# Self attention in a fused decoder layer: heads turned one by one ahead of the values products, without zero products between the turns, and the first two maxima head by head

## The chip, the cores and the metric

The kernel runs on the 8 cores of one Trainium2 chip. The cores do not talk to each other. Each has its own engines (TensorE for matrix products, VectorE, ScalarE, GpSimd, SyncE for transfers), which run their own instruction queues and wait for each other through semaphores. The metric is the device time in microseconds of the slowest core. TensorE, VectorE, ScalarE and GpSimd are PE, DVE, ACT and POOL in the rows of the profile; PEld is TensorE's loading of weights.

## What is computed

A decoder layer with layer norms ahead of its three parts: causal self attention with 8 heads of 16 and a head-wise geometric term, cross attention on 1601 context rows, and a mixture of 8 experts with a shared one. x is (4, 256, 128). The change lies in the self attention:

```
qkv = (x @ w_qkv).reshape(B, T, 3, H, hd)            # layer-normed x, H = 8, hd = 16
q, k, v = ... (B, H, T, hd)
scores = jnp.einsum('bhqd,bhkd->bhqk', q, k) * scale
scores = jnp.where(causal[None, None], scores, -jnp.inf)
scores = scores + head_scales[None, :, None, None] * geo   # geo: outer product of projections of q and k
attn = jax.nn.softmax(scores, axis=-1)
out = jnp.einsum('bhqk,bhkd->bqhd', attn, v).reshape(B, T, C)
x = x + out @ w_out
x = x + cross_attention(layernorm(x), ctx)
x = x + experts(layernorm(x))
```

## The kernel before

Each core computes one half (128 rows, on the partitions) of one batch entry. Keys and values of the self attention are those of all 256 rows, so each core computes them for both halves. All data are float32; masks and the zero products are bfloat16. Every engine's program is written out by hand in one block, so the order of each queue is the order of the code, and everything else is waits on semaphores.

The self attention goes through the heads in the order `ORDER` = 0, 2, 4, 6, 1, 3, 5, 7. A number n below counts in this order.

- TensorE (`score_head`, L406) computes the scores of a head, 128 queries by 256 keys, into one bank of PSUM (`score(h)`; even heads in the four banks of `scores`, odd ones in those of `upper`). A head's queries and keys lie on a strip of 32 partitions, so four heads of different strips run side by side. The mask is written into the bank first by a product (`mask`, L366).
- VectorE takes the negated row maximum of two heads at a time (`max_two`, L757) into `nmax`, once `score_filled` says that both are there.
- ScalarE takes the exponential of a head with that maximum as bias and sums it up on the way (L636) into `probs` and `den1`, and counts `probs_ready`.
- TensorE turns a head's 128x256 probabilities by two transposes (`turn_head`, L436) into a bank of `scores` whose own head is finished. `turned_bank` names three banks that take two heads each; heads 6 and 7 of the order go to two half banks, `last_bank`.
- VectorE copies the turned pairs to `probsT` in SBUF (`keep_two`, L763), ScalarE the last two heads (L610).
- TensorE multiplies by the values (`sum_heads`, L448), in tiles of 32 columns: four products, each in two passes and so eight records, for a pair of heads. They add up in `heads_bank`.
- VectorE then computes the reciprocals of the sums (L775, L776), which TensorE turns (L470) and ScalarE copies, prepares centred weights of the next stage (L782 to L793), and multiplies sums and reciprocals into `oT` (L796). TensorE takes it in L497 for the first residual sum; VectorE adds it to x (L801), ScalarE sums the squares (L615), GpSimd takes the power -1/2 (L320), and TensorE turns the result (L508). In between, it computes values of the cross attention (`context_values`, L481).

`fill` (L411) issues n products of zeros, 128x128 in bfloat16, into the unused half of a bank. Nobody reads them. `WARM_SCORES` and `WARM_TURNS` hold how many stand where; before the scores, 38 more stand at the start of the program (`WARM_START`, L359).

Of the kernel before, what the change touches and what calls it, by code (L numbers as in the profile page):

```python
# [17 lines left out]
ALU = mybir.AluOpType  # L18
ACT = mybir.ActivationFunctionType
X = mybir.AxisListType.X  # L20
# [27 lines left out]

WARM_SCORES = 10
WARM_TURNS = [5, 6, 4]  # L50
W = 2 * D
# [28 lines left out]
def decoder_half(nc, x_pack, xT, key_pack, qv_pack, cross_pack, ctxT, ffn_pack, down_b, expert_w, out):  # L80
    with ExitStack() as st:
# [270 lines left out]
        def _(pe):  # L352
# [51 lines left out]
            def score_head(h):  # L404
                rows = slice(h // 2 * W, (h // 2 + 1) * W)
                return mm(score(h), q[rows, h % 2, :], k[rows, :], start=False, stop=True)  # L406
# [8 lines left out]
            pe.wait_ge(q_ready, 1)  # L415
            score_head(0)
            score_head(2).then_inc(score_filled, 1)
# [15 lines left out]
            def turn_head(n, bank, at):  # L433
                pe.wait_ge(probs_ready, n + 1)
                for t in range(2):
                    last = tr(bank[:, at + t * P:at + (t + 1) * P], probs[:, ORDER[n], t * P:(t + 1) * P],  # L436
                              ident[:])
                return last

            def turn_two(n):  # L440
                turn_head(2 * n, turned_bank[n], 0)
                turn_head(2 * n + 1, turned_bank[n], T).then_inc(probs_turned, 1)

# [11 lines left out]

            turn_two(0)
            fill(turned_bank[1], WARM_TURNS[0])

            turn_two(1)
            sum_two(0)  # L460
            fill(turned_bank[2], WARM_TURNS[1])
            turn_two(2)
            sum_two(1)
            for n in range(2):
                turn_head(6 + n, last_bank[n], 0).then_inc(probs_turned, 1)
            sum_two(2)
            fill(bank_of(upper, 3), WARM_TURNS[2])

# [137 lines left out]
        def _(act):  # L606
# [27 lines left out]
            for n, h in enumerate(ORDER):  # L634
                act.wait_ge(max_ready, n // 2 + 1)
                a.activation(probs[:, h, :], score(h), ACT.Exp, bias=nmax[:, n:n + 1],  # L636
                             accum_out=den1[:, h:h + 1]).then_inc(probs_ready, 1)
# [72 lines left out]
        def _(dve):  # L710
# [44 lines left out]
            def max_two(n):  # L755
                dve.wait_ge(score_filled, n + 1)
                d.tensor_reduce(nmax[:, 2 * n:2 * n + 2], two_scores(n), X, ALU.max, negate=True  # L757
                                ).then_inc(max_ready, 1)
# [6 lines left out]

            max_two(0)
            max_two(1)
# [222 lines left out]
```

## Time and profile before

| | us |
|---|---|
| time before, median of 3 runs | 51.82 (51.72 to 51.87) |
| time of the profiled execution | 51.89 |
| its span, from the first to the last instruction, slowest core | 50.1 |
| spans of the 8 cores | 49.1 to 50.1 |
| mean granted TensorE clock of the cores | 0.99 to 1.0 |
| TensorE busy | 44.8 (89% of the span) |
| VectorE busy | 28.1 (56%) |
| ScalarE busy | 26.1 (52%) |
| GpSimd busy | 5.8 (12%) |

The rows quoted further down are of the slowest core. Times are counted from the start of its span. The busy time of TensorE contains zero products, and the ends of its records are modelled: of two products that follow each other without a gap the first record ends after the second one has begun. So what a product takes in a row of them is the distance of two starts, and not the length of a record. A row of the timeline gives the start of a run of equal records, the time from there to the end of the last one, and in brackets how long the engine sat idle before it and who ended that.

### The profile page before, as it was taken

The numbers are of one execution on the slowest core, as the hardware profiler recorded it, in microseconds if no ns is written. First come the engines' busy times: TensorE is split into PE (matmuls) and PEld (weight loads), VectorE is DVE, ScalarE is ACT, GpSimd is POOL, SyncE is SP. The second block draws the span as 40 slices with busy tenths as digits, with TensorE's granted clock in tenths as the row PEclk, the third lists the DMA queues.
The fourth block names the chain that finished last, engine by engine and source line by source line (L and its number), as shares of the span: only waits on it lengthen the run. The fifth ranks groups of instructions, "written<-read, shape, count | busy, mean of one in ns | idle before, by whom it ended". The sixth has DMA issues, their size and how long they took to land.

```text
span 50.1 us, 1069 instructions; the slowest of 8 cores (49.1 to 50.1 us)
## 1 busy us (share of the span) xinstructions
PE 44.8 (89%) x386; PEld 38.9 (78%) x386; DVE 28.1 (56%) x95; ACT 26.1 (52%) x86; POOL 5.8 (12%) x19
## 2 busy tenths in 40 slices
PE   2999999999999999999999929999999999999500
PEld 2999497478677799944999719999999999999300
DVE  0921837399759940428987452607898535318330
ACT  0901132479925229546978732399955954772000
POOL 4700280000000004000000031290000000000000
PEclk9999999999999999999999999999999999999999
DMA  0279989999899989997721000000000000000001
GB/s 0 10 247 265 271 240 257 277 314 334 294 304 366 392 314 334 334 303 211 199 110 31 0 0 0 0 7 0 0 0 0 0 0 0 0 13 0 0 0 52
DMA packets 1669, 6.86 MB, mean 137 GB/s; under 512 B 320, under 2 KB 960, under 8 KB 1280
## 3 DMA queue, kind: packets, MB, share of 16 engines
q1 hardware_dynamic: 1520, 6.60, 44.3%
q10 hardware_dynamic: 144, 0.20, 1.1%
q8 instruction: 3, 0.05, 0.4%
q14 instruction: 2, 0.02, 0.1%
HBM read 6.73 MB, written 0.07 MB: 136 GB/s over the span
## 4 chain that ended last, share of the span: by engine, by line
PE 80%; DVE 12%; issue 2%; ACT 1%; DVEq 0%
PE scores L572 17%; PE upper L587 16%; PE upper L359 9%; PE scores L516 5%; DVE nmax L757 5%; PE scores L448 5%; PE scores L481 4%; PE scores L538 4%; PE upper L526 3%; PE upper L538 2%; PE scores L436 2%; PE scores L366 2%; PE upper L481 2%; PE scores L406 1%; DVE probsT L763 1%
## 5 line engine op out<-in xcount | busy, mean ns | idle before, releaser
L706 ACT ACTIVATE hid<-scores,ffn_in 128x128 f32<-128x128 f32 x32 | 8.9, 374 | 3.1 <-PE scores L572 3.1
L587 PE MATMUL upper<-expert_in,hid 128*128 128x128 f32 x72 | 9.2, 275 | 0.0
L587 PEld LDWEIGHTS upper<-expert_in,hid 128*128 128x128 f32 x72 | 8.6, 192 | 0.0
L572 PE MATMUL scores<-x3T,expert_in 128*128 128x128 f32 x64 | 8.4, 276 | 0.0
L572 PEld LDWEIGHTS scores<-x3T,expert_in 128*128 128x128 f32 x64 | 7.7, 192 | 0.0
L359 PE MATMUL upper<-zeros 128*128 128x128 bf16 x40 | 4.5, 309 | 1.0 <-DVE zeros L720 1.0
L899 DVE SCALAR_TENSOR_TENSOR acc<-upper,mix,acc 128x128 f32<-128x128 f32 x8 | 2.8, 351 | 4.0 <-PE upper L587 3.9
L359 PEld LDWEIGHTS upper<-zeros 128*128 128x128 bf16 x40 | 4.2, 146 | 1.0 <-DVE zeros L720 1.0
L320 POOL TENSOR_TENSOR rstd<-var_eps,minus_half 128x1 f32<-128x1 f32 (+1 forms) x3 | 1.8, 606 | 24.9 <-ACT squares L615 21.5
L813 DVE TENSOR_REDUCE run_nmax<-scores 128x1 f32<-128x512 f32 (+2 forms) x4 | 2.2, 572 | 1.5 <-PE scores L516 1.5
L516 PE MATMUL scores<-cT,qx 128*128 128x512 f32 (+2 forms) x8 | 2.9, 499 | 0.0
L481 PE MATMUL scores<-wv,cT 65*128 65x129 f32 x18 | 2.7, 275 | 0.0
L436 PE MATMUL scores<-ident,probs 128*128 128x128 f32 x16 | 2.6, 281 | 0.0
L895 DVE SCALAR_TENSOR_TENSOR acc<-down_b_in,mix,acc 128x128 f32<-128x128 f32 x7 | 2.5, 352 | 0.2
L763 DVE COPY probsT<-scores 128x512 f32<-128x512 f32 x3 | 2.1, 688 | 0.9 <-PE scores L436 0.9
L448 PE MATMUL scores<-probsT,v 128*32 128x128 f32 x32 | 2.5, 279 | 0.1
L516 PEld LDWEIGHTS scores<-cT,qx 128*128 128x128 f32 x8 | 1.4, 190 | 1.2 <-issue 1.0
L481 PEld LDWEIGHTS scores<-wv,cT 65*128 65x128 f32 x18 | 2.4, 194 | 0.0
L636 ACT ACTIVATE probs<-scores,nmax 128x256 f32<-128x256 f32 x4 | 1.8, 472 | 0.9 <-DVE nmax L757 0.9
L538 PE MATMUL scores<-vx,cprobsT 128*128 128x129 f32 x16 | 2.1, 274 | 0.0
L448 PEld LDWEIGHTS scores<-probsT,v 128*32 128x32 f32 x32 | 1.5, 109 | 0.7 <-issue 0.3
L526 PE MATMUL upper<-ident,cprobs 128*128 128x128 f32 (+1 forms) x13 | 2.0, 279 | 0.0
(159 smaller groups left out, 75.2 us busy)
## 6 DMA issues: line engine op xcount, KB each, us to landing
expert_in<-expert_w SPq DMA_DIRECT2D x3, 1536.0 KB, 15.7
down_b_in<-down_b SPq DMA_DIRECT2D x1, 576.0 KB, 21.7
cT<-ctxT SPq DMA_DIRECT2D x1, 400.2 KB, 7.0
cross_in<-cross_pack SPq DMA_DIRECT2D x1, 384.0 KB, 5.3
key_in<-key_pack ACTq DMA_DIRECT2D x1, 192.5 KB, 4.3
qv_in<-qv_pack SPq DMA_DIRECT2D x1, 129.0 KB, 3.8
x_in<-x_pack SPq DMA_DIRECT2D x1, 128.5 KB, 4.1
xT_in<-xT SPq DMA_DIRECT2D x1, 128.0 KB, 4.1
```

The lines of the kernel that those rows point to most:

```text
L359: mm(prod[:, 0:P], zeros[:], zeros[:], start=True, stop=True)
L436: last = tr(bank[:, at + t * P:at + (t + 1) * P], probs[:, ORDER[n], t * P:(t + 1) * P], ident[:])
L448: last = mm(heads_bank[rows, :], head_values(t, h), probsT[:, h, t * P:(t + 1) * P], start=(h % 2 == 0 and t == 0), stop=(h % 2 == 1 and t ...
L481: last = mm(vx_bank[group][0:m, at:at + V], cT[0:KD + 1, j * P:j * P + m], wv[:], start=True, stop=True)
L516: mm(run_scores(i), qx[:], cT[:, lo:hi], start=True, stop=True).then_inc(cscore_filled, 1)
L526: last = tr(bank[0:m, n * P:(n + 1) * P], cprobs[:, j * P:j * P + m], ident[:])
L538: product = mm(bank, cprobsT[0:m, j, :], vx[0:m, j, :], start=(j == first), stop=(j == last))
L572: last = mm(scores[:, at:at + P], up_in(e, i), x3T[:] if e else x3cT[:], start=True, stop=True)
L587: last = mm(bank, hid[:, e % 4, i, :], down_in(e, i), start=(i == 0), stop=(e < E and i == IT - 1))
L706: a.activation(hid[:, e % 4, i, :], scores[:, at:at + P] if e else pre[:, i, :], ACT.Gelu, bias=ff("up_b")[:, e * IT + i:e * IT + i + 1]). ...
L763: d.tensor_copy(probsT[:, a:b + 1:b - a, :], turned_bank[n][:].rearrange("p (a k) -> p a k", a=2)).then_inc(probsT_ready[n], 1)
L899: last = d.scalar_tensor_tensor(out=acc[:], in0=down_bank[e % 3][:, 0:C], scalar=mix[:, e:e + 1], in1=acc[:], op0=ALU.mult, op1=ALU.add)
```

## The change

Three things are changed.

1. `WARM_SCORES` is 3 in place of 10, and `WARM_TURNS`, with 5, 6 and 4 zero products, is gone.
2. TensorE turns the first six heads one after the other, and only then multiplies by the values of the first pair. The turns of the last two heads stand one ahead of the second pair's products and one ahead of the third's.
3. VectorE takes the maxima of the first two heads one by one, each as soon as its own scores are counted; the other six stay in pairs. ScalarE's wait for a maximum counts accordingly.

```
-WARM_SCORES = 10
-WARM_TURNS = [5, 6, 4]
+WARM_SCORES = 3
...
-            score_head(0)
+            score_head(0).then_inc(score_filled, 1)
             score_head(2).then_inc(score_filled, 1)
             score_head(4)
             score_head(6).then_inc(score_filled, 1)
...
-            def turn_two(n):
-                turn_head(2 * n, turned_bank[n], 0)
-                turn_head(2 * n + 1, turned_bank[n], T).then_inc(probs_turned, 1)
+            def turned(n):
+
+                one, half = divmod(n, 2)
+                if one == PAIRS - 1:
+                    turn_head(n, last_bank[half], 0).then_inc(probs_turned, 1)
+                else:
+                    last = turn_head(n, turned_bank[one], half * T)
+                    if half:
+                        last.then_inc(probs_turned, 1)
...
-            turn_two(0)
-            fill(turned_bank[1], WARM_TURNS[0])
-
-            turn_two(1)
+
+            for n in range(6):
+                turned(n)
             sum_two(0)
-            fill(turned_bank[2], WARM_TURNS[1])
-            turn_two(2)
+            turned(6)
             sum_two(1)
-            for n in range(2):
-                turn_head(6 + n, last_bank[n], 0).then_inc(probs_turned, 1)
+            turned(7)
             sum_two(2)
-            fill(bank_of(upper, 3), WARM_TURNS[2])
...
-                act.wait_ge(max_ready, n // 2 + 1)
+
+                act.wait_ge(max_ready, n + 1 if n < 2 else n // 2 + 2)
...
             def max_two(n):
-                dve.wait_ge(score_filled, n + 1)
+                dve.wait_ge(score_filled, n + 2)
...
-            max_two(0)
+            for n in range(2):
+                dve.wait_ge(score_filled, n + 1)
+                d.tensor_reduce(nmax[:, n:n + 1], score(ORDER[n]), X, ALU.max, negate=True).then_inc(max_ready, 1)
             max_two(1)
```

TensorE's queue from the last scores (`upper<-k,q`) to the last product with the values (`scores<-probsT,v`), before; `ident,probs` are the turns, two transposes a head, and `zeros` the zero products:

```order
L406 MATMUL upper<-k,q 128x256 x4
L411 MATMUL upper<-zeros 128x128 x10
L436 MATMUL scores<-ident,probs 128x128 x4
L411 MATMUL scores<-zeros 128x128 x5
L436 MATMUL scores<-ident,probs 128x128 x4
L448 MATMUL scores<-probsT,v 32x128 x4
L411 MATMUL scores<-zeros 128x128 x6
L436 MATMUL scores<-ident,probs 128x128 x4
L448 MATMUL scores<-probsT,v 32x128 x4
L436 MATMUL scores<-ident,probs 128x128 x4
L448 MATMUL scores<-probsT,v 32x128 x4
L411 MATMUL upper<-zeros 128x128 x4
```

The same stretch of TensorE's queue in the changed kernel:

```order
L405 MATMUL upper<-k,q 128x256 x4
L410 MATMUL upper<-zeros 128x128 x3
L435 MATMUL scores<-ident,probs 128x128 x12
L453 MATMUL scores<-probsT,v 32x128 x4
L435 MATMUL scores<-ident,probs 128x128 x2
L453 MATMUL scores<-probsT,v 32x128 x4
L435 MATMUL scores<-ident,probs 128x128 x2
L453 MATMUL scores<-probsT,v 32x128 x4
```

All six turns of the first three pairs now stand ahead of the first products with the values, the last two heads' turns are parted by the second pair's products, and of 25 zero products three are left. Behind these rows stand, in both, the transpose of the reciprocals and the last four products with the values.

VectorE's queue from the queries and keys to its last maximum, before:

```order
L748 SCALAR_TENSOR_TENSOR q<-upper,qv_in,rstdT 128x128 x2
L753 TENSOR_TENSOR k<-upper,rstdT 128x128 x2
L757 TENSOR_REDUCE nmax<-scores 128x2 x2
L757 TENSOR_REDUCE nmax<-upper 128x2 x2
L763 COPY probsT<-scores 128x2x256 x3
```

And in the changed kernel:

```order
L750 SCALAR_TENSOR_TENSOR q<-upper,qv_in,rstdT 128x128 x2
L755 TENSOR_TENSOR k<-upper,rstdT 128x128 x2
L770 TENSOR_REDUCE nmax<-scores 128x1 x2
L759 TENSOR_REDUCE nmax<-scores 128x2
L759 TENSOR_REDUCE nmax<-upper 128x2 x2
L765 COPY probsT<-scores 128x2x256 x3
```

The first of the four reductions over two heads has become two over one head, so that VectorE has one instruction more ahead of its copies.

## Rows read from the trace of the kernel before

**Rows 1.** The page's first line: span, instructions, cores.

```profile
span 50.1 us, 1069 instructions; the slowest of 8 cores (49.1 to 50.1 us)
```

**Rows 2.** Chain that ended last, in order of time: start us, us, what.

```profile
0.99 4.23 PE upper L359 x38
...
9.62 2.55 DVE nmax L757 x4
...
12.82 0.63 PE scores L448 x8
```

**Rows 3.** Timeline, VectorE: start us, us, instruction, idle before.

```profile
9.62 1.29 DVE L757 TENSOR_REDUCE nmax<-scores 128x2 f32<-128x512 f32 x2 [0.80 <-PE scores L406]
10.83 1.34 DVE L757 TENSOR_REDUCE nmax<-upper 128x2 f32<-128x512 f32 x2
12.08 1.42 DVE L763 COPY probsT<-scores 128x512 f32<-128x512 f32 x2
14.37 0.69 DVE L763 COPY probsT<-scores 128x512 f32<-128x512 f32 x1 [0.87 <-PE scores L436]
...
17.43 0.28 DVE L796 TENSOR_TENSOR oT<-scores,rdenT 128x128 f32<-128x128 f32 x1
```

**Rows 4.** Timeline, ScalarE's exponentials and the weight load that waits for one.

```profile
10.35 0.47 ACT L636 ACTIVATE probs<-scores,nmax 128x256 f32<-128x256 f32 x1 [0.85 <-DVE nmax L757]
...
12.33 0.20 PEld L436 LDWEIGHTS scores<-ident,probs 128*128 128x128 f32 x2 [0.18 <-ACT probs L636]
...
12.61 0.49 ACT L636 ACTIVATE probs<-upper,nmax 128x256 f32<-128x256 f32 x1
...
12.96 0.23 ACT L636 ACTIVATION_READ_ACCUMULATOR probs<-upper,nmax 128x1 f32 x1
```

**Rows 5.** Timeline, TensorE's products, from the last scores to L497.

```profile
10.71 0.73 PE L411 MATMUL upper<-zeros 128*128 128x128 bf16 x10
11.28 0.61 PE L436 MATMUL scores<-ident,probs 128*128 128x128 f32 x4
...
12.00 0.77 PE L436 MATMUL scores<-ident,probs 128*128 128x128 f32 x4
12.82 0.63 PE L448 MATMUL scores<-probsT,v 128*32 128x128 f32 x8
13.38 0.51 PE L411 MATMUL scores<-zeros 128*128 128x128 bf16 x6
13.73 0.61 PE L436 MATMUL scores<-ident,probs 128*128 128x128 f32 x4
14.27 0.63 PE L448 MATMUL scores<-probsT,v 128*32 128x128 f32 x8
14.83 0.66 PE L436 MATMUL scores<-ident,probs 128*128 128x128 f32 x4
15.41 0.63 PE L448 MATMUL scores<-probsT,v 128*32 128x128 f32 x8
...
16.21 0.28 PE L470 MATMUL upper<-ident,rden_wide 128*128 128x128 f32 x1
16.42 0.64 PE L448 MATMUL scores<-probsT,v 128*32 128x128 f32 x8
...
17.31 0.61 PE L481 MATMUL scores<-wv,cT 65*128 65x129 f32 x4
17.86 0.46 PE L497 MATMUL scores<-wout,oT 128*128 128x129 f32 x2
```

**Rows 6.** Groups by line and shape, VectorE: busy us, mean ns, idle before.

```profile
L813 DVE TENSOR_REDUCE run_nmax<-scores 128x1 f32<-128x384 f32 x1 | 0.6, 558 | 0.0
...
L813 DVE TENSOR_REDUCE run_nmax<-scores 128x1 f32<-128x193 f32 x1 | 0.3, 348 | 0.0
```

**Rows 7.** Timeline, GpSimd's power and the transpose that follows it.

```profile
19.24 0.55 POOL L320 TENSOR_TENSOR rstd<-var_eps,minus_half 128x1 f32<-128x1 f32 x1 [11.63 <-ACT squares L615]
...
19.84 0.13 PEld L508 LDWEIGHTS upper<-ident,rstd 128*128 128x128 f32 x1
```

**Rows 8.** Busy time by stretch: stretch, us, busy by engine, clock, DMA.

```profile
28.70:31.30 2.60, 1.61 (x13) 1.41 (x12) 0.93 (x3) 0.66 (x3) 0.55 (x1) 1.00 0.00 0
```

## Prediction

> **What bounds the kernel now.** I read four views, in this order. The page gives the frame: on the slowest core the span is 50.1 us, and all times below are of this core [rows 1]. The chain of waits says what that busy time is worth near the change: from 9.62 us the end of the program hangs for 2.55 us on VectorE's four row maxima, then on the first copy of turned probabilities, and from 12.82 us on TensorE without a break [rows 2]. So from 12.82 us on, what stands in TensorE's queue counts in full, zero products too, as long as the other engines keep ahead. The timelines of VectorE, ScalarE and TensorE then say when each head becomes available. A maximum over two heads takes 0.69 us and the next starts 0.60 us after it (9.62, then the pair from 10.83) [rows 3]. ScalarE waits for the first until 10.35, then does a head every 0.45 us (10.35 to 12.61 are five heads), and a head is complete, with its sum read out, 0.56 to 0.58 us after its start (12.61 to 12.96 + 0.23) [rows 4]. TensorE does not follow that rhythm: head 5 (the sixth) is complete at 13.19, but its turn ends at 13.73 + 0.61 = 14.34, because one sum and six zero products stand ahead of it [rows 4, 5]. That 0.9 us of lateness is what the change can win.
>
> **Maxima head by head.** Two maxima of 128x256 replace one of 128x512. The trace of before has no 128x256 reduction; its neighbours on the same engine take 348 ns for 193 columns and 558 ns for 384 [rows 6], and a third of the way between them gives 417 ns, 0.33 us from start to start (a reduction's successor starts 0.08 us before its end, as above). I take that; the ends of its range are 348 and 558 ns. The first still starts at 9.62: the four even heads' scores are computed side by side, each on its own strip of 32 rows, in one burst, so waiting for head 0 alone buys next to nothing. Maxima: 9.62 to 10.04, 9.95 to 10.37, then the pairs at 10.28, 10.88 and 11.49, which end at 10.97, 11.57 and 12.18. The last pair's end was 12.17 before (10.83 + 1.34), so VectorE is as late as before with its copies: the extra reduction costs it nothing, since the last pair used to be held for 0.04 us by ten zero products, of which three are left. ScalarE starts at 10.07 in place of 10.35, then 10.53, and the third at 11.01, where it waits 0.03 us for the pair's maximum; from there it is 0.25 us ahead of before. Heads are complete at 10.63, 11.10, 11.57, 12.03, 12.49, 12.93, 13.38 and 13.83.
>
> **TensorE up to the sixth head.** Ten zero products take 11.28 - 10.71 = 0.57 us [rows 5], so three end the stretch at 10.88; head 0 is complete by then. Its turn is two transposes, 0.11 us each in a row. Every later head is waited for: 0.05 us from completion (the fourth head starts at 12.61 - 2 x 0.45 = 11.71 and is complete 0.57 later, 12.28) to the weight load at 12.33 [rows 4], then 0.17 us for the first transpose after a wait (the four of the row at 12.00 end at 12.77, a record is 0.28 long as that of 16.21, so the fourth starts at 12.49 or 12.50, where the third started at 12.33) and 0.11 for the next (0.61 - 0.28 = 0.33 for the three steps between four starts at 11.28) [rows 5]. The sixth head's turn so begins at 12.98 and its second transpose at 13.15, ending 13.42. The five zero products of before between the second and third head's turns lay in a wait for ScalarE and would cost nothing here either; what counts is that no sum and none of the six behind it stand in front of the sixth head.
>
> **TensorE from there.** Before: from 14.06, the last start of the same turn (14.34 - 0.28), to 16.42, the last group of sums, 2.36 us. Now, with prices from [rows 5]: a group of sums takes 0.56 us including the change of tile size (12.82 to 13.38); two transposes between groups take 0.58 - 0.22 = 0.36 (14.83 to 15.41 are four); the transpose of the reciprocals 0.21 (16.21 to 16.42). Thus: 0.20 to the first group (14.27 - 14.06), 13.35; turn of head 6 at 13.91 (complete since 13.38); second group 14.27; turn of head 7 at 14.83 (complete since 13.83); third group 15.19; reciprocals' transpose 15.75; last group 15.96. One more group and one split turn stand behind the sixth head, and six plus four zero products (0.35 + 0.23) are gone. Against 16.42 the gain is 0.46 us. The covers hold: the copies of the first two pairs are done by 12.08 + 1.42 = 13.50 as before [rows 3], the third starts at 13.46 (0.03 to 0.04 us behind the turn, as at 14.37) and ends at 14.15, ahead of 15.19. ScalarE's copy of head 7 starts at 14.83 + 0.16 + 0.28 + 0.03 = 15.30 and, if it is as long as an exponential of the same size (0.47), ends by 15.77, 0.19 us ahead of the last group: this is the next thing to be late.
>
> **What follows on.** VectorE's third copy is early by 14.37 - 13.46 = 0.91 us, and with it the whole list behind it (reciprocals, means, centred weights, bias), which stood in front of oT: oT started at 17.43 although the sums had ended at 16.42 + 0.64 = 17.06 [rows 3, 5]. Now VectorE is free at 16.52, the sums end at 16.60, oT runs 16.64 to 16.92. The product that takes it (L497) started 0.15 us after oT's end, 0.21 us after the record ahead of it where 0.11 would do; now it is ready at 17.07 and TensorE arrives at 17.65 - 0.46 + 0.11 = 17.30: 0.56 us early. It no longer follows a wait, so its two passes lie 0.11 apart in place of 0.46 - 0.27 = 0.19, another 0.07 us. The next stage is paced by that product through x1, its squares and GpSimd's power: TensorE loads L508 at 19.84, 0.05 us after GpSimd's end at 19.24 + 0.55 [rows 7]. So the shift is carried over, 0.63 us; I take 0.61, as two-digit readings add up. From there to the end the chain is the same work with the same waits, and no load stands in it.
>
> **The sum.** The profiled execution took 51.89 us (span 50.1 and 1.8 around it): 51.89 - 0.61 = 51.28. The median of the runs is 0.07 lower: **51.2 us**. Ends: with 558 ns for the small maximum ScalarE's third head starts at 9.62 + 0.47 x 2 + 0.69 + 0.03 = 11.28 and its 0.25 us are gone: 0.36 gained, 51.5. With 348 ns the pair's maximum starts at 9.62 + 0.26 x 2 = 10.14 and the third head at 10.86 or, behind the two before it, at 10.91; 0.70 is gained, 51.1.
>
> **Rival 1, the clock: slower.** The zero products also keep TensorE running. Ten of them take 57 ns each from 10.71 us on, which is the 2.4 GHz level; at the start 38 took 4.23 us, 111 ns each, the 1.2 GHz level [rows 2, 5]. In the changed kernel the stretch from 11.1 to 13.2 us holds two transposes in every 0.45 us and no fill. If the clock falls to its lower level at the end of it, the work from 13.35 us on takes twice as long until the level rises. Should that last as long as those 38 products did, 4.23 us, it costs half of it, 2.1 us, so 51.2 + 2.1 = **53.3**. For it: TensorE has not been as thinly loaded for 2 us anywhere ahead of this place. Against it: from 28.70 to 31.30 TensorE is busy for only 1.61 of 2.60 us, around two waits, and the granted clock stays at 1.00 [rows 8]. It decides from the first core on that falls, as the slowest core is the time. 10%. The Trainium skill speaks against this change here: its page "TensorE: Matmul & The Clock Gate", section "A second HAM failure mode: psum-queue depth-cycling", tells of a kernel in which short idle times between groups of products made the clock swing between its levels. By that rule the time would be that of this rival; the trace's row at 28.70 does not bear it out, and nothing in it shows a fall before the end.
>
> **Rival 2, no gain.** The small maximum costs as much as the large one (0.69, 0.60 to the next), because a fixed part weighs more than the neighbours let see. ScalarE's third head then starts at 9.62 + 1.20 + 0.69 + 0.03 = 11.54, 0.28 us later than before; the last sums come at 15.96 + (11.54 - 11.01) = 16.49, and only the closed gap at L497 is left: **51.8**, no difference. Against it: 348 ns at 193 columns. 6%.
>
> **Rival 3, half a gain.** The shift is lost in part behind the last sums: ScalarE's copy of head 7 late by more than its 0.19 us, or GpSimd's chain not following L497's second pass; worth 0.1 to 0.3 of the 0.61: **51.55**. 8%.
>
> **How the numbers follow.** Forecast with its own range 51.1 to 51.5: 71%. More than that, below 51.1: 5%. Rivals 1, 2, 3: 10, 6 and 8%. A change of 0.3% is 0.16 us, about what a measurement of this kernel can tell from none: faster than 51.66 is 71 + 5 + 7 = 83%, within it 7%, slower 10%. The range 51.0 to 51.6 leaves out rivals 1 and 2 and a little on either side.
>
> **What would show it.** On a core whose first scores start at 8.87 as here: first maximum 0.42 us long; exponentials from 10.07, the third from 11.01; the sixth head's turn from 12.98; the sums start at 13.35 and the last group at 15.96; the third copy on VectorE at 13.46; L497 with no wait at 17.30; L508 at 19.22, again behind GpSimd; granted clock 1.00 and 56 ns steps of zero products after 7 us. Wrong would be a pair's maximum that waits, a turn that starts well after its head's completion, or any stretch in which transposes lie 0.21 us apart.

## The result, and the profile after

The changed kernel took **52.61 us** (median of 4 runs, 52.45 to 52.78), the kernel before, on the same chip, 51.84 us (51.72 to 51.97, 4 runs). The ratio is 1.0148 [1.0101, 1.0195]: 1.5% slower, where 51.2 us had been forecast, faster. The ratios leave out executions in which the cores of a die ran longer at a lower granted clock, and any that took over 1.5% more than the fastest of their kernel; where few are left by that, the text says how many.

The first line of the page of the changed kernel does not show a slower kernel.

```profile
span 49.5 us, 1026 instructions; the slowest of 8 cores (48.3 to 49.5 us)
```

The span of the slowest core is 0.6 us **shorter** than before [rows 1]. The profiled execution took 52.78 us, so 3.28 us lie around that span, where 51.89 - 50.1 = 1.79 us did before. The other three executions say the same: device time less the longest span of a core is 2.95, 2.89 and 3.32 us. Below this difference is called the time around the span; it is read to 0.1 us, as spans are.

**Inside the span.** VectorE's timeline of core 1, the slowest again (start us, us, instruction, idle before):

```profile
9.54 0.76 DVE L770 TENSOR_REDUCE nmax<-scores 128x1 f32<-128x256 f32 x2 [0.79 <-PE scores L405]
10.21 0.68 DVE L759 TENSOR_REDUCE nmax<-scores 128x2 f32<-128x512 f32 x1
10.81 1.28 DVE L759 TENSOR_REDUCE nmax<-upper 128x2 f32<-128x512 f32 x2
12.01 2.07 DVE L765 COPY probsT<-scores 128x512 f32<-128x512 f32 x3
...
16.72 0.29 DVE L800 TENSOR_TENSOR oT<-scores,rdenT 128x128 f32<-128x128 f32 x1 [0.19 <-PE scores L453]
```

It answers to [rows 3]. The two small maxima are there, 0.67 us from the start of the first to that of the pair behind them; the three copies follow each other without the 0.87 us of waiting that stood before the third; oT starts at 16.72 in place of 17.43, and it now waits for TensorE's sums (0.19 us), where VectorE's own list had stood in front of it. The view by line and shape of the same engine gives the size of the new reduction (busy us, mean ns, idle before):

```profile
L770 DVE TENSOR_REDUCE nmax<-scores 128x1 f32<-128x256 f32 x2 | 0.8, 419 | 0.8 <-PE scores L405 0.8
```

ScalarE's timeline, against [rows 4]: the first exponential starts 10.00 - 9.54 = 0.46 us after the first maximum (10.35 - 9.62 = 0.73 before), and five heads take 12.29 - 10.00 = 2.29 us, 0.46 us a head.

```profile
10.00 0.47 ACT L638 ACTIVATE probs<-scores,nmax 128x256 f32<-128x256 f32 x1 [0.57 <-DVE nmax L770]
...
12.29 0.48 ACT L638 ACTIVATE probs<-upper,nmax 128x256 f32<-128x256 f32 x1
12.65 0.21 ACT L638 ACTIVATION_READ_ACCUMULATOR probs<-upper,nmax 128x1 f32 x1
```

TensorE's timeline, against [rows 5]: twelve transposes of six heads in one row, then three times sums and a turn.

```profile
10.64 0.34 PE L410 MATMUL upper<-zeros 128*128 128x128 bf16 x3
10.82 2.53 PE L435 MATMUL scores<-ident,probs 128*128 128x128 f32 x12
13.28 0.63 PE L453 MATMUL scores<-probsT,v 128*32 128x128 f32 x8
13.84 0.44 PE L435 MATMUL scores<-ident,probs 128*128 128x128 f32 x2
...
15.14 0.63 PE L453 MATMUL scores<-probsT,v 128*32 128x128 f32 x8
15.70 0.33 PE L471 MATMUL upper<-ident,rden_wide 128*128 128x128 f32 x1
15.96 0.64 PE L453 MATMUL scores<-probsT,v 128*32 128x128 f32 x8
...
16.85 0.61 PE L482 MATMUL scores<-wv,cT 65*128 65x129 f32 x4
17.30 0.39 PE L498 MATMUL scores<-wout,oT 128*128 128x129 f32 x2
```

The last group of sums starts at 15.96 in place of 16.42, the product that takes oT (L498, L497 before) at 17.30 in place of 17.86. In the chain of waits the twelve transposes stand as pairs, each waited for: `10.98 0.53 PE scores L435 x4`, then a pair at 11.55, 12.00, 12.46 and 12.91 us. The clock over this stretch (columns as in [rows 8]: busy us of PE, PEld, DVE, ACT and POOL with counts, clock, DMA share, GB/s) stayed at its upper level, 2.4 GHz, with 14 products in 2.3 us. The row still counts TensorE as busy for 2.21 us of them, as the ends of its records are modelled; what was tried here is a sparse row of transposes and not an idle engine.

```profile
11.00:13.30 2.30, 2.21 (x14) 1.03 (x12) 2.29 (x4) 2.30 (x12) 0.00 (x0) 1.00 1.01 406
```

A table sets both kernels against each other, as the median over the eight cores, in us from the start of the core's first score product. It takes out that cores start a little apart.

| | first exponential | turn of the sixth head | first sums | last sums | product that takes oT | end of y |
|---|---|---|---|---|---|---|
| before | 1.47 | 5.08 | 3.95 | 7.54 | 8.99 | 39.25 |
| after | 1.19 | 4.11 | 4.47 | 7.15 | 8.49 | 38.69 |
| forecast, from 8.87 | 1.20 | 4.11 | 4.48 | 7.09 | 8.43 | 38.64 |

So the work up to y is 0.57 us shorter; 0.61 had been forecast.

**Outside the span.** Instructions themselves are loaded by DMA. The page lists that under its queues, and for the changed kernel (the profiled core) it reads

```profile
q8 instruction: 2, 0.03, 0.3%
```

The page before had three packets (q8 instruction: 3, 0.05, 0.4%). Queue 8 brings TensorE's instructions, 16 KB in a packet: in the experiments below, edits of TensorE's program alone move its third packet from 51 to 45 us, while the two on queue 14 stay at 25 to 28 and 31 to 34 us. The DMA view by stretch finds the third of before on core 1 between 43 and 46 us (it starts at 44.24 and takes 0.90 us):

```profile
DMA packets 1, 0.02 MB, mean 5 GB/s; under 512 B 0, under 2 KB 0, under 8 KB 0
## 3 DMA queue, kind: packets, MB, share of 16 engines
q8 instruction: 1, 0.02, 1.9%
```

In the changed kernel the same stretch of core 1 is empty, and the packet is found from 50 to 54 us, behind the span's end at 49.5:

```profile
DMA packets 1, 0.02 MB, mean 4 GB/s; under 512 B 0, under 2 KB 0, under 8 KB 0
## 3 DMA queue, kind: packets, MB, share of 16 engines
q8 instruction: 1, 0.02, 2.1%
```

It starts at 51.71 us and takes 1.32 us. On core 3 it starts at 51.13, on core 7 at 50.53, 2.2 us after the last instruction on each of the three; on the other five the record has no third packet at all, and whether it came there isn't known. Before, all eight cores had it between 42.8 and 44.3 us. The new suspicion is therefore that the execution doesn't end before the last block of instructions is there, that this block is now loaded only at the end, and that the 1.1 to 1.5 us more around the span are that load. The Trainium skill, page "Runtime: NRT & Kernel Launch", section "Instruction fetch mechanics", says that each engine's sequencer fetches its instructions through a DMA queue of its own, in blocks of 16 KiB, while it runs the ones before, and that crossing a block's boundary is mostly hidden. The trace agrees on the size, and in the kernel before on the hiding (around its third load, from 43 to 46 us, TensorE is busy for 3.00 of 3.00 us); the experiments ask whether it holds for the last block here.

### The profile page after: what moved, and what is told of

Same layout as the page of the kernel before. It is cut to its first block, busy times and chain, and to the rows that moved or that the text cites. A ratio compares the mean times of both kernels' runs of the same rounds, so it can differ in the third digit from the quotient of the medians.

```text
span 49.5 us, 1026 instructions; the slowest of 8 cores (48.3 to 49.5 us)
## 1 busy us (share of the span) xinstructions
PE 44.2 (89%) x364; PEld 38.1 (77%) x364; DVE 28.1 (57%) x96; ACT 26.3 (53%) x86; POOL 5.8 (12%) x19
## 3 DMA queue, kind: packets, MB, share of 16 engines
q1 hardware_dynamic: 1520, 6.60, 44.6%
## 4 chain that ended last, share of the span: by engine, by line
PE 87%; DVE 6%; issue 1%; ACT 1%; DVEq 0%
PE scores L573 17%; PE upper L588 16%; PE upper L358 9%; PE scores L435 6%; PE scores L517 5%; PE scores L453 5%; PE scores L482 4%; PE scores L539 4%; PE upper L527 3%; PE upper L539 2%; PE upper L482 2%; PE scores L365 2%; PE scores L405 1%; PE upper L405 1%; DVE q L750 1%
## 5 line engine op out<-in xcount | busy, mean ns | idle before, releaser
L435 PE MATMUL scores<-ident,probs 128*128 128x128 f32 x16 | 3.3, 298 | 0.1
L435 PEld LDWEIGHTS scores<-ident,probs 128*128 128x128 f32 x16 | 1.6, 141 | 1.5 <-ACT probs L638 1.2
```

## The experiments

The edits are few. PAD means a line at the end of TensorE's program, behind the loop that issues its last product:

```
             for e in range(EX):
                 if e + 2 < EX:
                     up(e + 2)
                 down(e)
+            fill(bank_of(scores, 0), 22)
```

These are zero products whose results nobody reads; TensorE runs them between 45.3 and 48.4 us (e1 and e3), while VectorE finishes y and it is stored, so they cost nothing inside the span. TensorE has 801 instructions in the trace before and 757 after, since 22 products with their weight loads went. "Around" is the time around the span, and "third packet" the start of TensorE's third load. Packets are recorded for one execution of each kernel, the profiled one; of the others the time around the span is known. In the experiments the kernel before ran again, 61 times in all: 1.74 to 2.35 us lie around its span, over 1.90 in 19 of them, at spans like the others'. So it too may have its last load late now and then, although the one profile of it doesn't show that.

### e1: the changed kernel, with 22 products at its end

The edit is PAD as above, on the changed kernel. The number of instructions is again that of before.

> The changed kernel with 22 zero products more at the very end of TensorE's program, behind its last product (L588 to L593), where nothing waits for them; TensorE's program so has as many instructions as before. In the trace of the changed kernel the span is 49.5 us, 0.6 shorter than before, but the time is 52.8: what lies around the span grew from 1.8 to 3.3 us, and a 16 KB packet of the instruction queue q8 that came at 44.2 us before comes at 51.7 us, after the span. Theory A (the shorter program lets TensorE's last block of instructions be loaded only after the kernel's last instruction, and the end of the execution waits for it): the packet is back inside the span, around the span 1.8 us, time 51.2 to 51.4. Theory B (the time around the span follows from the order of turns and the missing products among them, not from the program's length): span 49.5, time 52.6 as the changed kernel.

Measured: 51.30 us (51.14 to 51.42, 4 runs), 0.9881 [0.9823, 0.9938] against before. The span is 49.5 us as without PAD and the schedule of the table is the same to 0.01 us, but around it lie 1.74 to 1.82 us in place of 2.9 to 3.3. The third packet comes at 44.6 to 45.1 us on all eight cores. On core 1, from 43 to 47 us:

```profile
q8 instruction: 1, 0.02, 1.5%
```

Work was added and the kernel became 1.3 us faster. What is lost after the change is lost outside the span, and it comes back with instructions that compute nothing.

### e2: the same with 4 products

```
-            fill(bank_of(scores, 0), 22)
+            fill(bank_of(scores, 0), 4)
```

> The changed kernel with 4 zero products more at the end of TensorE's program (8 instructions). Theory A: where the block ends is not known to the instruction; the packet came after 753 of 801 TensorE instructions before, and the changed kernel has 757 in all, so 8 more should bring it into the span, near 47 us; its 1.3 us are then over at the end of the span: 51.2 to 51.5. If the block ends further on, 52.6. Theory B: 52.6.

Measured: 51.31 us (51.19 to 51.38, 4 runs), 0.9889 [0.9836, 0.9942]; around 1.78 to 1.82; third packet at 44.4 to 45.3 us on all cores. Four do as much as 22. It isn't how long the program's tail is.

### e3: the kernel before, with 22 products at its end

PAD on the kernel before: the control for what the products themselves do.

> Control: the kernel before with the same 22 zero products at the end. Theory A: its last block was loaded inside the span already, so nothing changes: 51.8, ratio within 0.3% of 1. Should a longer program help by itself (a third theory, C), it would be faster than 51.6.

Measured: 51.96 us (10 runs, 9 of them in the ratio), 0.9995 [0.9958, 1.0032]; around 1.77 to 1.90; third packet 42.6 to 45.9 us. No gain and no loss that can be told: the products themselves don't make a kernel faster.

### e4: the kernel before, its zero products taken away and nothing else

```
-WARM_SCORES = 10
-WARM_TURNS = [5, 6, 4]
+WARM_SCORES = 3
...
-            fill(turned_bank[1], WARM_TURNS[0])
...
-            fill(turned_bank[2], WARM_TURNS[1])
...
-            fill(bank_of(upper, 3), WARM_TURNS[2])
```

The order of the turns and the maxima in pairs stay as before.

> The kernel before, with three zero products ahead of the turns in place of ten and none between the turns: the first part of the change alone, the order and the maxima as before. TensorE's program is then as short as that of the changed kernel. Theory A: the packet falls after the span and the time is 3.0 to 3.3 us above the span; the span itself loses what the products cost on the path, six and four of them, 0.3 to 0.6 us, 49.5 to 49.8; time 52.5 to 53.1. Theory B (it is the new order that costs): 51.3 to 51.8.

Measured: 52.72 us (52.33 to 52.91, 4 runs), 1.013 [1.0062, 1.0199]. The work up to y is 0.36 us shorter (38.90 against 39.25), and around the span lie 2.73 to 3.21 us. The third packet comes at 50.8 to 51.9 us on cores 3, 5 and 7, at 42.0 on core 1, and is in no record of the rest. So it takes neither the new order nor the small maxima: taking the 22 products away is enough to lose the time.

### e5: the changed kernel, with a single product at its end

> The changed kernel with one zero product more (2 instructions) at the end of TensorE's program; with 8 instructions more the last load of instructions came at 44.4 to 45.3 us and the time was 51.3. Theory A says that it is a mark in the program, not the amount of work, that decides: either 51.3 with the packet near 45 us on all cores, or 52.6 with no packet inside the span, and nothing between. A theory in which the zero products at the end help in proportion (B2) gives 52.6 less a quarter of 1.3 us, 52.3.

Measured, with `fill(bank_of(scores, 0), 1)` as PAD: 51.36 us (51.19 to 51.42, 4 runs), 0.9873 [0.9806, 0.9941]; around 1.79 to 1.83; third packet at 43.9 to 45.2 us on all cores. From 43 to 46 us on core 4, the slowest:

```profile
q8 instruction: 1, 0.02, 2.0%
```

One product, two instructions, is worth 1.25 us. The load starts 0.6 to 1.2 us before that product runs (at 45.1 to 46.2 us), so it isn't the product's work that brings it. If the length of the program alone decides, then 757 instructions are too few and 759 enough; e9 tests that.

### e6: e4 with 22 products at the end

> The kernel before with three zero products ahead of the turns and none between them (first part of the change alone), and 22 at the end of TensorE's program, so that its length is as before. Theory A: 1.3 us less than the same kernel without them (52.7), 51.4 to 51.5: the time around the span is back at 1.8 us; what is left against 51.9 is the six and four products' own cost in front of the sums. Theory B: 52.7.

Measured: 51.54 us (median of 9 of 12 runs), 0.9941 [0.9897, 0.9984]; around 1.74 to 1.83 in all of its executions; third packet at 44.2 to 45.6 us; work up to y 38.89, as in e4. With the last load in its place, e4's shorter span is worth what it shows: 0.3 us.

### e7: the changed kernel, maxima in pairs again, with 22 products at the end

Besides PAD, the edit is this.

```
-            score_head(0).then_inc(score_filled, 1)
+            score_head(0)
...
-                act.wait_ge(max_ready, n + 1 if n < 2 else n // 2 + 2)
+                act.wait_ge(max_ready, n // 2 + 1)
...
-                dve.wait_ge(score_filled, n + 2)
+                dve.wait_ge(score_filled, n + 1)
...
-            for n in range(2):
-                dve.wait_ge(score_filled, n + 1)
-                d.tensor_reduce(nmax[:, n:n + 1], score(ORDER[n]), X, ALU.max, negate=True).then_inc(max_ready, 1)
+            max_two(0)
```

> The changed kernel with all maxima in pairs again and 22 zero products at the end: the order of turns without the third part of the change. By the prediction's sum the exponentials start 0.28 us later and the third head 0.25 us later, and TensorE follows them up to the sixth head, so the time is 0.25 us above the changed kernel with the same end: 51.55, and the sixth head's turn begins 0.25 us later. If the first maxima are worth nothing: 51.3.

Measured: 51.59 and 51.60 us (2 of 4 runs, too few for a ratio); around 1.77 to 1.80; third packet at 44.5 to 45.9 us. The work up to y takes 38.96 us: 0.27 more than with single maxima. Times from two executions say little by themselves; the 0.27 is the median over the eight cores' records.

### e8: the kernel before, with the first two maxima head by head

The reverse of e7's edit, on the kernel before: single maxima, turns and zero products unchanged.

> The kernel before with the first two maxima head by head and nothing else: length of TensorE's program as before. ScalarE starts 0.28 us earlier, but TensorE does not follow it, since from 12.82 us on it works without a gap behind VectorE's first copy, which comes as late as before: time 51.8 to 51.9, no difference. If the maxima were the bound in this order too: 51.6.

Measured: ratio 0.9992 [0.9942, 1.0042] (7 of 10 runs); work up to y 39.25 us, as before. ScalarE starts 0.28 us earlier and TensorE takes nothing of it, since the sixth head's turn stands behind sums and zero products as before. One thing came unasked: the profiled execution has 2.31 us around its span and not 1.8, and its third packet lies at 50.3 to 51.3 us on cores 0, 1 and 4 and at 42.5 to 43.8 on the rest. A kernel of 801 instructions can have it late too; the scatter of the kernel before itself, up to 2.35 us around the span, says that this needs no edit.

### e9: the single product earlier in the program

```
+            fill(bank_of(scores, 3), 1)
             pe.wait_ge(x2_ready, 1)
```

The changed kernel, with its 759 instructions as in e5; but the product stands ahead of TensorE's wait for x2, which ends near 28 us (it runs at 26.8 to 27.6 us; the expectation says 29).

> The changed kernel with one zero product more, not at the end but in TensorE's wait ahead of the transpose of x2 (near 29 us), where TensorE idles for half a microsecond. Theory A (only the length of TensorE's program counts): 51.3 to 51.4, the packet of the instruction queue near 45 us and 1.8 us around the span. Theory D (what helped was work at the end, behind the last product, which keeps TensorE's queue occupied while the rest finishes): 52.6.

Measured: 52.44, 51.43, 52.45 and 52.44 us; around 3.24, 2.03, 2.95 and 2.94. The three long ones lie 2% above the short one at the same spans (49.2 to 49.5), so no ratio is given. On core 1 of the profiled execution the packet is found between 50 and 54 us again:

```profile
q8 instruction: 1, 0.02, 2.0%
```

The packet is also behind the span on core 3 (51.31 us), and in no record of the other six. The same number of instructions as e5, and 2.9 us or more lie around the span in three executions of four. Length alone doesn't decide.

### e10: the changed kernel, with waits at its end

```
+            for _ in range(4):
+                pe.wait_ge(zeros_ready, 1)
```

These are four waits that are fulfilled from the start. They do no work on the array. In the trace they show as three instructions more.

> The changed kernel with four waits on a semaphore that has long been set at the end of TensorE's program: instructions of its sequencer, but no work for the array. Theory A: 51.3 to 51.4, if they are kept as instructions of their own (the trace of TensorE then has up to four more). If it takes products: 52.6.

Measured: 51.42 us (51.26 to 51.54, 4 runs), 0.9881 [0.9824, 0.9939]; around 1.74 to 1.86; third packet at 46.2 to 47.0 us on all cores, some 2 us later than in e5 but inside the span. Products are not needed, instructions near the end are. That excludes what a running array might do for the end of the program.

### e11: fewer products ahead of the turns, four at the end

```
-            score_head(7)
-            fill(bank_of(upper, odd_bank[7]), WARM_SCORES).then_inc(score_filled, 1)
+            score_head(7).then_inc(score_filled, 1)
...
+            fill(bank_of(scores, 0), 4)
```

This is the sharpest trial for the clock, the prediction's first rival: not one zero product is left ahead of the turns.

> The changed kernel without the last three zero products ahead of the turns too, and four at the end so that its length suffices. TensorE is then thinner still from 10.7 to 13.2 us. By my first rival (the clock falls when TensorE idles between the turns) this is the kernel most exposed: 52 to 53.5 and a granted clock under 1.00 in the middle. By the schedule the first turn is 0.1 to 0.2 us earlier but every later one waits for ScalarE, so 51.3, and the clock stays at 1.00 until the last product.

Measured: 51.16 us (51.08 to 51.30, 4 runs), 0.983 [0.9772, 0.9888], around 1.78 to 1.81. The third packet is at 41.3 to 44.5 us on all cores. Over the same stretch as above, on its core 5:

```profile
11.00:13.30 2.30, 2.21 (x14) 1.10 (x16) 2.19 (x5) 2.30 (x11) 0.00 (x0) 1.00 0.93 299
```

The granted clock is 1.00 and the mean over each core 0.999 to 1.000. This has the lowest median of all versions, 1.7% below before. Its work up to y is as long as that of the changed kernel (38.69), so its lead over e1 and e2 is scatter and not shown to be a gain.

### e12: the changed kernel, with ten products ahead of the turns

```
-WARM_SCORES = 3
+WARM_SCORES = 10
```

> The changed kernel with ten zero products ahead of the turns again, none between them: seven more than in the changed kernel, 14 instructions, where they stood before. Theory A: long enough, 1.8 us around the span; the products delay the first head's turn by up to 0.4 us and the second's a little, but the sixth waits for ScalarE, whose last pair of maxima is held for 0.04 us: 51.3 to 51.4.

Measured: 51.93 us (51.02 to 52.81, 10 runs); work up to y 38.68. The ratio of 0.9907 [0.9853, 0.9961] rests on the four shortest of them; of the six that it leaves out, five have 2.0 to 3.3 us around the span, the very effect in question, so it says nothing of the typical execution. Around the span lie 1.77 to 3.34 us, spread over that whole width. The third packet of the profiled execution, the shortest of the ten, is at 42.1 to 42.9 us on seven cores and at 50.3 on core 0. With seven products (14 instructions) far ahead of the end, long times around the span are rarer than in the changed kernel. They are not gone.

### e13 and e14: four and ten products in the middle

As e9, with 4 and 10 in place of 1.

> The changed kernel with four zero products more in TensorE's wait ahead of the transpose of x2 (near 29 us), eight instructions, as many as the four at the end that gave 51.3 us with the load inside the span in every run. One product at this place (e9) gave 52.4, one at the end (e5) 51.4, with the same number of instructions. Theory A1 (the length alone decides, and the edge lies between the two kernels' unseen instructions): 51.3 to 51.4, about 1.8 us around the span in every run. Theory A2 (instructions behind the last product count, others do not): 52.4 to 52.7.

> The same with ten products, 20 instructions, at the same place, where they still fit into TensorE's idle time. A1: 51.3 to 51.5 and 1.8 us around the span. A2: 52.4 to 52.7. A third outcome, A3 (length matters, but ahead of the end it only makes an early load likely, as in the kernel with ten products ahead of the turns, whose runs scatter from 1.8 to 3.3 us): single runs between 51.2 and 52.8.

Measured for e13: 52.57 us (52.09 to 52.81, 5 runs), 1.0144 [1.0091, 1.0196]; around 2.71 to 3.13; packets at 50.4 to 51.3 us on cores 1, 2 and 7, at 45.0 on core 3, and in no record of the other four. It has the 765 instructions of e2, which took 51.31 us: the number is the same and the places differ, and with them 1.26 us. All five executions are in the ratio, so this is the clean form of what e9 says.

Measured for e14: 51.69 us (median of 11, 51.18 to 52.38); around 1.76 to 2.88. The ratio of 0.9928 [0.9888, 0.9968] leaves out the three longest (52.12 to 52.38, with 2.5 to 2.9 us around spans as short as the others'), so it flatters this kernel. Third packet at 50.4 to 50.9 us on four cores, 45 on two, 40 on two. With 777 instructions it scatters as e12 does with 771.

### e15: one product in front of the last product

```
                 if e == E:
+                    fill(bank_of(scores, 0), 1)
                     pe.wait_ge(acc_ready, 1)
```

One product again, and 759 instructions; now not behind TensorE's last product but directly ahead of it.

> The changed kernel with one zero product directly ahead of TensorE's last product, in front of its wait for acc, where it costs at most 0.06 us. It is near the end of the program, but not behind the last product. A1: as e9, 52.4, or if the edge is that fine, 51.4. A2: 52.4 to 52.7. If the late position alone helped: 51.4 in every run, as with one product behind it.

Measured: 51.37 us (51.27 to 51.42, 6 runs), 0.9909 [0.988, 0.9939]; around 1.76 to 1.82; third packet at 44.0 to 45.1 us on all cores. The work up to y is 0.11 us longer here (38.79; at most 0.06 had been expected). Being the last thing in the program is not what matters. Being near the end is.

### All of them together

| | edit | TensorE's instructions | around the span, us | third packet | us |
|---|---|---|---|---|---|
| before | | 801 | 1.7 to 2.4 | in the span | 51.8 to 52.2 |
| e8 | before, single maxima | 801 | 1.7 to 2.3 | mixed | 51.90 (7 of 10 runs) |
| after | | 757 | 2.9 to 3.3 | behind it on 3 cores | 52.61 |
| e4 | before, products taken away | 757 | 2.7 to 3.2 | behind it on 3, in it on 1 | 52.72 |
| e9 | 1 in the middle | 759 | 2.0 to 3.2 | behind it on 2 | 51.43, 52.44 x 2, 52.45 |
| e13 | 4 in the middle | 765 | 2.7 to 3.1 | behind it on 3, in it on 1 | 52.57 |
| e12 | 7 ahead of the turns | 771 | 1.8 to 3.3 | mixed | 51.0 to 52.8 |
| e14 | 10 in the middle | 777 | 1.8 to 2.9 | mixed | 51.69 |
| e15 | 1 ahead of the last | 759 | 1.8 | in the span | 51.37 |
| e5 | 1 at the end | 759 | 1.8 | in the span | 51.36 |
| e11 | 3 taken away, 4 at the end | 759 | 1.8 | in the span | 51.16 |
| e10 | 4 waits at the end | 760 | 1.7 to 1.9 | in the span | 51.42 |
| e2 | 4 at the end | 765 | 1.8 | in the span | 51.31 |
| e1 | 22 at the end | 801 | 1.7 to 1.8 | in the span | 51.30 |
| e7 | pairs, 22 at the end | 801 | 1.8 | in the span | 51.59, 51.60 |
| e6 | e4 and 22 at the end | 801 | 1.7 to 1.8 | in the span | 51.54 |
| e3 | before and 22 at the end | 845 | 1.8 to 1.9 | in the span | 51.96 |

"In the span" means on all eight cores, "mixed" that every core has a third packet, some in the span and some behind it; where fewer than eight cores are named, the rest have no record of one.

**The end of the load is the end of the time.** The DMA records of the profiled executions tie the two together more closely than the time around the span does. In all seven kernels in which a core had the load behind its span, the device time is the moment at which the last of these packets ends, less 0.24 or 0.25 us: after 53.03 against 52.78, e4 53.15 and 52.91, e8 52.75 and 52.51, e9 52.68 and 52.44, e12 51.26 and 51.02, e13 52.33 and 52.09, e14 51.93 and 51.69. In e13 and e14 that packet lies on core 7 and core 1, and not on the core with the longest span (3 and 2), which had its load at 45 us: the execution ends with the core that loads last. In e12 the late packet ends so early that it costs nothing (1.82 us around the span). What stays not shown is whether the program waits for the load or the device time only runs on until it has ended.

**Three theories** had been set against each other. Length alone falls by e2 against e13. A place behind the last product falls by e15. What holds in every run: instructions near the end of TensorE's program, of whatever kind and from two on, bring the load into the span on every core of the profile, and no execution of those nine kernels (52 in all) has more than 1.90 us around its span; two or eight instructions farther ahead don't (e9, e13); 14 or 20 there (e12, e14) make the late load less frequent. **What stays open** is why the place matters. The second load moves too: it comes at 29.2 to 32.1 us in after, e1, e2, e4 to e7, e9 to e11 and e15, and at 25.3 to 27.6 us in before, e3, e8 and e12 to e14; but the third is early and late in both groups. Nor is it the number of instructions already run: in e13 and e14 the second load starts, on every core, before the added products run (26.6 to 27.9 us), and still comes some 4 us earlier than without them. How the sequencer decides when to ask for a block was not tried.

## Why the prediction was wrong

**The sum is the step that failed.** It said that the profiled execution was "51.89 us (span 50.1 and 1.8 around it)" and took 0.61 from the whole, which holds the 1.8 us constant. They became 2.9 to 3.3 us. The removed instructions were priced by the time in which TensorE ran them and hid behind others; that they also fill the blocks that TensorE's sequencer loads had no term. Against the forecast, 0.04 us of the gain up to y is missing, and 1.1 to 1.5 us came on around the span. Its sentence on the rest of the program, "no load stands in it", spoke of the chain inside the span only. With the load back in the span (e1, e2, e5, e15) the changed kernel takes 51.30 to 51.37 us, which lies in the forecast's own range of 51.1 to 51.5. None of the rivals was this one: the 10% for slower were the clock's.

**Maxima head by head: right.** 419 ns measured for 417 interpolated from [rows 6]; 0.67 us for two from start to start against 2 x 0.33. The first exponential is at 1.19 us from the first score product, 1.20 had been said. VectorE was not late with its copies.

**TensorE up to the sixth head: right.** Turn of the sixth head at 4.105 us, 4.11 forecast; every pair is waited for, 0.45 us apart. The reason given, that no sum and no zero product stands ahead of it, is what e8 bears out: with these left in place the earlier exponentials are worth nothing.

**TensorE from there: 0.06 us off.** The first sums came at 4.474 us (4.48), the last at 7.151 (7.09). Most of it is the transpose of the reciprocals, taken as 0.21 us from [rows 5]. It took 15.96 - 15.70 = 0.26. It now stands directly between two groups of sums, which have another tile size, with no zero products ahead of it; in e4, e6 and e7, which lack these products too, it takes the same 0.26 us on every core. The two split turns took 0.37 us each in place of 0.36.

**ScalarE's copy of the eighth head: right**, the last sums did not wait for it; it took 0.38 us in place of 0.47 and ended at 15.63, 0.33 us ahead of them. Rival 3 did not happen.

**What follows on: right, but for oT.** The third copy has no wait in front of it. oT starts 0.71 us earlier, where 17.43 - 16.64 = 0.79 had been forecast: it began 0.12 us after the sums' last record ends (15.96 + 0.64), and not 0.04, which cost nothing. Further, the product behind it no longer waits (two passes in 0.39 us, 0.46 before, [rows 5]), and the loading of the transpose behind GpSimd's power follows its end by 0.05 us as in [rows 7]. The timeline has both:

```profile
18.60 0.55 POOL L319 TENSOR_TENSOR rstd<-var_eps,minus_half 128x1 f32<-128x1 f32 x1 [12.28 <-ACT squares L616]
...
19.20 0.13 PEld L509 LDWEIGHTS upper<-ident,rstd 128*128 128x128 f32 x1
```

The shift was carried to the end of y without loss: 8.99 - 8.49 = 0.50 us at the product that takes oT, and 0.57 at y, as its second pass comes 0.07 us sooner.

**Rival 1, the clock: did not happen.** Granted clock 1.00 in the thin stretch, and in e11 without any filling. The page "TensorE: Matmul & The Clock Gate" of the Trainium skill was cited for it, section "A second HAM failure mode: psum-queue depth-cycling"; over 2.3 us with a pair of transposes every 0.45 us the granted clock stayed at 1.00, so such a swing did not come here.

**What each part is worth.** On the way to y, the products taken away alone 0.36 us (e4), with the new order but pairs 0.30 (e7), single maxima alone 0.00 (e8), everything 0.57. So single maxima are worth 0.27 us on top of the new order, and nothing on top of the old one with its zero products. The new order by itself doesn't pay: 0.30 against the 0.36 of e4. Single maxima in the old order without zero products were not run, so how much of the 0.27 needs the new order is not shown.

## What to carry to other kernels

Compare the device time less the span, not the span alone: this change made the span 0.6 us shorter and the kernel 0.8 us slower, and the trace of it stood in one line of the page, in the count of instruction packets. Where a kernel is changed by a few instructions and the time around its span moves, look for the last packet of the engine's instruction queue; if it comes after the last instruction, one cheap instruction near the end of that engine's program may bring it back (here 52.61 to 51.36 us). An edit whose two halves have been priced as one sum should also be priced one by one: here the single maxima were worth nothing while the rest stayed as it was.

## What the runs showed of the hardware

- The last load of TensorE's instructions can lie outside the span and in the time. In the four kernels that had it there on two or three cores and mostly no record of it on the rest (after, e4, e9, e13), all executions but one show 2.7 to 3.3 us around the span; in the nine with instructions added near the end, 1.7 to 1.9. A packet took 0.9 to 1.5 us, and the device time followed the end of the last one at a constant distance in seven kernels (0.24 or 0.25 us). No run delayed the load by itself. Here the measurement differs from what the Trainium skill says in the section named above, that crossing a block's boundary is mostly hidden: at the end of the program the late load goes with 1.1 to 1.5 us more.
- Waits that never wait (e10) count as instructions for this too: with four of them the load, at 50.5 to 51.7 us in the changed kernel, came at 46.2 to 47.0 us.
- Where some cores have the load late and others not (e8, e12, e14), the time around the span varies between executions of the same kernel (1.8 to 3.3 us in e12), and in the kernel before it varies from 1.7 to 2.4 us. Such scatter is a sign to look at these packets.
- A transpose between two groups of sums, in another tile size than theirs, takes 0.26 us from start to start, and 0.21 with four zero products of its own tile size ahead of it.
- VectorE's maximum over 256 columns of PSUM takes 419 ns, against 348 at 193 and 558 at 384 columns [rows 6], and 680 over two heads of 256.
